# Gated cross-attention and FFN: the quantised activations of batch row 1 turned by DMA transposes instead of TensorE

**Profiler page.** One profiled execution on the slowest core, in us unless ns is written; L12 is line 12 of the kernel. 1 busy time (PEld: TensorE's weight loads), 2 busy tenths in 40 slices (PEclk: granted clock), 3 DMA queues, 4 the chain that ended last, 5 costly groups with the idle time before them and its releaser, 6 DMA issues.

```text
span 596.7 us, 10254 instructions
## 1 busy us (share of the span) xinstructions
PE 578.4 (97%) x4023; PEld 421.3 (71%) x4040; DVE 482.0 (81%) x1047; ACT 174.3 (29%) x219; POOL 39.4 (7%) x69
## 2 busy tenths in 40 slices
PE   7989988999999999999999899999999999999997
PEld 7658864786748876587756777568684886748863
DVE  5897995778988689896894978978799778996861
ACT  2174245121431324222431134312243121431110
POOL 2451100000001000000000100000000000000000
PEclk9999999999999999999999999999999999999999
DMA  8999998932045220532117222171211600041001
GB/s 316 232 213 213 212 217 170 342 108 104 2 79 203 72 71 14 129 140 71 70 27 188 68 70 71 29 190 63 70 70 39 173 0 0 1 101 41 1 1 70
DMA packets 41248, 63.45 MB, mean 106 GB/s; under 512 B 28992, under 2 KB 28992, under 8 KB 39936
## 3 DMA queue, kind: packets, MB, share of 16 engines
q1 hardware_dynamic: 35600, 46.15, 25.2%
q0 software_dynamic: 5616, 16.91, 14.5%
HBM read 65.28 MB, written 8.39 MB: 123 GB/s over the span
## 4 chain that ended last, share of the span: by engine, by line
PE 84%; DMA 7%; DVE 5%; issue 2%; POOL 0%; another core or an unknown queue 0%; DVEq 0%; POOLq 0%
PE ps_up L565 20%; PE ps_gate L565 20%; PE ps_down L578 12%; PE ps_misc L578 12%; PE ps_misc L481 8%; DMA w_down<-down_main 7%; PE ps_misc L513 7%; PE ps_gate L570 1%; DVE w_down L863 1%; DVE stats L704 1%; PE ps_gate L513 1%; PE ps_up L513 1%; PE ps_misc L444 0%; DVE xT L747 0%; DVE qrow L872 0%
## 5 line engine op out<-in xcount | busy, mean ns | idle before, releaser
L565 PE MATMUL ps_gate<-qT,w_gate 128*128 128x256 bf16 x1344 | 161.1, 273 | 4.6 <-DVE act_sb L811 3.0
L565 PE MATMUL ps_up<-qT,w_up 128*128 128x256 bf16 x1344 | 161.0, 273 | 1.1 <-ACT qT L376 1.1
L565 PEld LDWEIGHTS ps_gate<-qT,w_gate 128*128 128x128 bf16 x1344 | 131.3, 98 | 24.9 <-issue 5.2
L565 PEld LDWEIGHTS ps_up<-qT,w_up 128*128 128x128 bf16 x1344 | 130.8, 98 | 21.8 <-issue 5.0
L385 ACT ACTIVATE act_sb<-ps_gate,fac 128x512 f32<-128x512 f32 x80 | 54.8, 686 | 257.9 <-DVE hq L852 153.4
L811 DVE SCALAR_TENSOR_TENSOR act_sb<-ps_up,fac,act_sb 128x512 f32<-128x512 f32 x80 | 59.9, 748 | 35.2 <-PE ps_up L565 29.6
L578 PE MATMUL ps_down<-w_down,hq 128*128 128x512 bf16 x343 | 78.3, 379 | 5.0 <-DMA w_down<-down_main 4.6
L578 PE MATMUL ps_misc<-w_down,hq 128*128 128x512 bf16 x344 | 79.8, 379 | 0.4
L578 PEld LDWEIGHTS ps_down<-w_down,hq 128*128 128x128 bf16 x352 | 34.2, 98 | 44.1 <-issue 5.0
L578 PEld LDWEIGHTS ps_misc<-w_down,hq 128*128 128x128 bf16 x352 | 34.4, 98 | 41.5
L837 DVE SCALAR_TENSOR_TENSOR act_sb<-hmag,act_sb 128x512 f32<-128x512 bf16 x88 | 60.4, 686 | 1.1
(11 more groups left out here) (102 smaller groups left out, 397.5 us busy)
## 6 DMA issues: line engine op xcount, KB each, us to landing
x_row<-x SPq DMA_DIRECT2D x16, 512.0 KB, 4.2
out<-x_row SPq DMA_DIRECT2D x14, 512.0 KB, 7.2
xT<-x_t SPq DMA_DIRECT2D x6, 1024.0 KB, 6.8
ctxT<-ctx_t SPq DMA_DIRECT2D x12, 512.0 KB, 4.7
ctx_sb<-ctx SPq DMA_DIRECT2D x6, 1024.0 KB, 4.9
w_gate<-gate_main POOLq DMA_DIRECT2D x10, 512.0 KB, 19.9
w_up<-up_main POOLq DMA_DIRECT2D x10, 512.0 KB, 21.5
w_down<-down_main POOLq DMA_DIRECT2D x3, 1536.0 KB, 44.5
```

Of the source, the lines that this page charges most:

```text
L565: m = pe.matmul(bank[p % 2][:, i * SEQ:(i + 1) * SEQ], wt[:, p, k, i * P:(i + 1) * P], qT[:, w, k, :], start=(k == 0), stop=(k == KD - 1))
```

**Timings so far.**

| what | value |
|---|---|
| time, median of 3 | 599.4 us (598.81 to 600.39) |
| the profiled execution: time, span | 598.88 us, 596.7 us |
| TensorE busy in the span | 578.4 us (97%) |
| VectorE, ScalarE busy | 482.0 us (81%), 174.3 us (29%) |
| TensorE's granted clock over the span | 0.999 |
| chain of what ended last | PE 84%, DMA 7%, DVE 5%, issue 2% |
| down product of row 0 on TensorE | from 84.11 to 108.01 us of the span |
| TensorE waiting there for down weights | 4.6 us, 3 times |
| row 1's quantised tiles written by VectorE, ends | 88.5, 92.5, 99.7, 101.3 us |
| VectorE waiting for a turned tile of row 1 | 2.8 us, once |
| a DMA transpose of one tile, issue to landing (rows 2 and on) | 3.0 us |

**Task.**

```python
# x, ctx: (8, 256, 1024) f32; gate_w, up_w: (2752, 1024); down_w: (1024, 2752)
def ffn(x):
    q = lambda v, s: clip(v / s, -448, 448).astype(float8_e4m3fn).astype(f32) * s
    gate = einsum('bsh,ih->bsi', q(x, gate_in), gate_w * gate_s)
    up   = einsum('bsh,ih->bsi', q(x, up_in),   up_w * up_s)
    return einsum('bsh,ih->bsi', q(silu(gate) * up, down_in), down_w * down_s)

x = x + tanh(g_xattn) * attention(key=ctx, value=ctx, query=layernorm(x))
x = x + tanh(g_ffn) * ffn(layernorm(x))
```

**Modification.** The four tiles of row 1 are turned by DMA transposes that SyncE issues after the loads of row 1 and before those of row 2. The 32 transposes of TensorE in `down_row0` and the four copies of ScalarE are gone, and the waits are renumbered (a semaphore of a turned tile now counts 16 per row from row 1 on).

```diff
@@ block.sync
             load_ctx(1, ctx_row1, s_ctx_row1)
 
+            for j in range(NJ):
+                turn_q(1, j)
             sp.wait_ge(s_wd[3], 32)
             for t in range(TT):
                 load_x(2, t, s_x[t])
-            sp.wait_ge(s_q, 2 * NJ)
             load_xt(2, xT, s_xt)
@@ block.scalar, row
-                if first(b):
-                    for j in range(NJ):
-                        q_evac(a, j)
@@ block.tensor, product
-                if p == 0 and opening(b):
-                    pe.wait_ge(s_qe, NJ * b + TT * (w + 1))
+                if p == 0 and first(b):
+                    pe.wait_ge(s_qe, TT * (w + 1))
                 elif p == 0:
                     for t in range(TT):
-                        pe.wait_ge(s_qt[TT * w + t], 16 * b - 16)
+                        pe.wait_ge(s_qt[TT * w + t], 16 * b)
@@ block.tensor, down_row0
-                    if k == 2 * STEP - 1:
-                        q_transposes(1, 0)
-                        q_transposes(1, 1)
-                    if k == 3 * STEP - 3:
-                        q_transposes(1, 2)
-                        q_transposes(1, 3)
@@ block.vector, row_subtract
-                if j >= 2 and opening(a):
-                    dve.wait_ge(s_qx, NJ * a + j - 1)
+                if j >= 2 and first(a):
+                    dve.wait_ge(s_qx, j - 1)
                 elif j >= 2:
-                    dve.wait_ge(s_qt[j - 2], 16 * a - 16)
+                    dve.wait_ge(s_qt[j - 2], 16 * a)
```

More of the change, by code:

```diff
@@ L542, in q_transposes @@
                     pe.wait_ge(s_qe, NJ * a + j - 1)
-                elif first(a):
+                else:
                     pe.wait_ge(s_x1, NG)
-                else:
-                    pe.wait_ge(s_h, PAIRS)
                 for k in range(KD):
```

**Estimate beforehand.** At the end of row 0's down product TensorE was taken as bound by down-weight arrival. Weights 3.4 us later (106.0 us) plus 3.45 us of last blocks start row 1 at 109.5, not 108.0: +1.5 us, 600.9 us, range 598.4 to 604.0.

**Outcome.** Slower: a run takes 0.61% more time than it did.

| | before | with the change |
|---|---|---|
| time, median of 4 runs each | 599.46 us (598.81 to 600.39) | 602.44 us (602.1 to 603.99) |
| ratio | | 1.0061, 95% interval 1.0043 to 1.0079 |
| the profiled execution: time, span | 598.88, 596.7 us | 603.99, 601.8 us |
| TensorE busy in the span | 578.4 us (97%) | 579.2 us (96%) |
| granted clock over the span | 0.999 | 0.994 |

The kernel became slower, by some 3 us. The profiled execution with the change is the slowest of its four, and the one before, at 598.88 us, lies at the fast end of its own, so the parts read from the two traces add up to more than the difference of the medians. Lines of the code moved: the gate and up products are now L561, the down product L574, the write of `qrow` L862.

A forecast was written before the change was run, and what follows sets the result against it.

The forecast's parts named there:

- What TensorE gains by losing its two groups of 16 transposes: End of row 0's down product: only the second group is on the path, about 0.9 us, if the weights are there.
- what the transposes take there, the weights lose: Row 0's down product: DMA engines are full, so transpose time delays the down weights; last piece at 106.0 instead of 102.6 us.
- 3.4 us of delay for the last piece of weights: Down-weight stream: first two tiles cost 2.7 us, half the third 0.7 us; the fourth comes behind the weights.
- The share of 1.00 of the DMA engines: Stretch with down weights: the engines' share is already 1.00, so what the transposes take there, the weights lose.
- The 1.4 us of all 16 engines: Each of row 1's four DMA transposes: 2 x 0.50 + 2 x 0.18 = 1.4 us of all 16 DMA engines.
- much later landings: Row 1's turned tiles: landing much later could add TensorE waits for them; no size given.
- Nothing behind gives this back: After row 1's products begin at 109.5 instead of 108.0 us, nothing later recovers the delay; sum +1.5 us.
- +1.5: Start of row 1's products: 109.5 instead of 108.0 us, after the last weights at 106.0 and 3.45 us of four blocks.
- the prediction's mechanism: End of row 0's down product: transposes take DMA time from the down weights, whose last piece comes 3.4 us later.

**Why the prediction missed its main step.**

The forecast was 600.9 us (range 598.4 to 604.0), a little slower, with "within 0.3%" likeliest at 0.52. The measured time, 602.44 us, lies in the range; the ratio of 1.0061 (1.0043 to 1.0079) is slower by over 0.3%, the outcome with a chance of 0.42.

- What TensorE gains by losing its two groups of 16 transposes was forecast as about 0.9 us, the second group alone, since the first stands ahead of a wait for down weights that only grows. That held: with only the two late tiles turned by DMA, the stretch from the start of row 0's down product to row 1's first up product shrank by 0.88 us, and that kernel was faster than the one before (597.64 us against 598.74, ratio 0.9977, 0.9958 to 0.9996).
- The step that failed is "what the transposes take there, the weights lose", with 3.4 us of delay for the last piece of weights. Measured was 0.4 us: the last packet of weights ended 18.7 us after the start of the down product, before the change 18.3, and TensorE did not wait for it. The share of 1.00 of the DMA engines said that the stretch was full, not who would give way. For each packet of weights, about 12 KB and 0.93 us of an engine, one packet of a transpose got through, 256 bytes; the weights kept 97.8% of the engines' time beside a transpose's 3.7%. It is the transposes that starved: the first took 16.6 us to land, where one beside no weights takes 3.0 to 3.5.
- The 1.4 us of all 16 engines that the prediction charged for one transpose is a share of packet times, and such times overlap: once the weights were through, the first two transposes showed 268.1% of the engines' time in one microsecond. It was too much beside weights in packets of 12 KB, where the whole stream lost 0.4 us. In a run with the weights in packets of 2 KB it was about right: 394 packets of transposes there cost 0.12 of 0.83 MB in 4 us, 0.58 us, which makes some 1.5 us for the 1,056 packets of one transpose (an estimate).
- The main cause of the measured outcome: the first two transposes landed only after the weights had ended. VectorE waited 11.0 us for the slot of the first (it writes four tiles through two slots) before it could write tile 2, the fourth transpose was issued at 108.9 us, and TensorE stood still for 3.92 us before row 1's first up product. With tiles 2 and 3 in buffers of their own, all four tiles turned by DMA and the first two issued as early, the kernel took 598.34 us against 598.74 before (ratio 0.9991, 0.9977 to 1.0005). With the four transposes held back until the weights had landed, TensorE's wait was 4.37 us and the ratio 1.01: the early issue was worth next to nothing. The prediction named much later landings in half a sentence and gave them no time.
- A term was missing: behind the wait the granted clock was 0.50 for some microseconds, and two products took 1.67 us longer. With small matmuls filling the wait the clock stayed at 1.00 and the same products took their usual time, 3.49 us instead of 5.16.
- "Nothing behind gives this back" held in the traces: from the second up product to row 1's down product both show 46.76 us.

In the trace -0.80, +4.08 and +1.67 us make +4.95 us for the stretch, where the forecast had +1.5. That the total came so near is luck: the delay forecast for the weights stood in for a wait with another cause. How far it depends on the sizes of the packets, another run shows: with the weights in packets of 2 KB they lost 14% of their pace beside the transposes (0.71 MB in 4 us, alone 0.83), the last four blocks of the down product began 3.0 us later, and the kernel took 602.66 us against 599.0. There the prediction's mechanism did act, and TensorE's wait for the turned tile shrank to 0.51 us.

Not settled is the low clock behind the jump of the loop in the profiled execution, where the trace is 1.09 us longer. Such stretches come and go in the kernel before as well: of its 22 runs those with a mean granted clock of 0.999 or 1.0 had spans of 595.1 to 596.9 us, those with 0.994 spans of 597.9 to 598.8 us. The mean over the 22 was 0.9970, over the four with the change 0.9945. The low clock behind the 3.92 us of waiting, about 3.4 us at half clock (0.59, 0.50, 0.50 and 0.70 in the four microseconds from 113 us on), makes 0.0028 of the span (an estimate), which is all of this difference; so nothing shows that the change brings low stretches elsewhere, though four runs are few.

The Trainium skill, page "DMA: Bandwidth & Descriptors", section "Queues, rings and completion order", says that a DMA engine takes turns between the queues that have work, and switches at packet boundaries, a packet there being typically 9 to 17 descriptors. The trace agrees on the turns, but not on their length: they go by the packets that the profile counts, of 12 KB or of 256 bytes, one for one (81 to 79, 90 to 90 and, with weights in 2 KB packets, 397 to 394), and the 90 of each in 2 us are under 6 for each of the 16 engines. Here the measurement decides. The Trainium skill, page "TensorE: Matmul & The Clock Gate", section "What's actually happening", says that a gate sets TensorE's clock by how busy it has lately been. The trace agrees: 0.50 behind 3.92 us of waiting, 1.00 where the wait was filled.

**What to carry to other kernels.**

A full set of DMA engines did not share its time evenly between queues here: compare packets, not bytes. A transfer of many small packets (256 bytes) issued into a stream of large ones (12 KB) cost the stream 0.4 us and landed when the stream had ended; beside packets of 2 KB it did cost the stream, 14% of its pace. So ask which of the two gives way, who waits for it, and through which buffer it holds the next one back. Here the same move paid where it was issued at the tail of the stream (two tiles, ratio 0.9977) and lost where it was issued early with two slots (four tiles, 1.0061).

**What the runs showed of the hardware.**

- A DMA transpose of 128x1024 bf16 (1,056 packets) took 3.0 us from issue to landing without weights beside it and 16.6 us beside them; held back until the weights had landed, it took 3.0 to 3.5 us and was done almost as soon.
- Two queues with work on the same engines passed one packet each in turn, whatever their sizes: 81 to 79 with weights of 12 KB, 397 to 394 with weights of 2 KB.
- Waits of 2 to 4 us on TensorE were followed by a granted clock of 0.50 in some executions and not in others. It was 0.50 behind 3.92 and 4.37 us (the change; the transposes held back), behind 3.2 us with weights in small packets, and behind 2.07 us in the kernel with four slots. In the profiled execution with the change a wait of 2.07 us at the same place was not followed by it. At the jump of the loop 3.05 us were, with the change, and 2.96 us before it were not. Where such a wait is made longer by taking work away ahead of it, part of the gain is at risk: 1.69 us in the kernel with four slots.
